# Attention with keys on the partitions: softmax maxima from a one-pass product, fp32 values on half-arrays, division after the value product

**Profile.** The page is one execution under the profiler, slowest core; times in us unless marked ns, Lnnn a source line. Parts: engine busy times, 40 slices in busy tenths (PEclk is TensorE's granted clock), DMA queues, the critical chain, the costliest instruction groups (busy, mean ns, idle before and its releaser), DMA issues.

```text
span 824.1 us, 16289 instructions
## 1 busy us (share of the span) xinstructions
PE 782.6 (95%) x5176; PEld 696.5 (85%) x5176; DVE 596.9 (72%) x1351; ACT 516.2 (63%) x1376; POOL 363.9 (44%) x420
## 2 busy tenths in 40 slices
PE   9889989999899998999998899999999999999997
PEld 6569979889798897989987788888788888888886
DVE  3799999999999999999898845353366665445333
ACT  2579989988898898999998733232223333233322
POOL 3277887978879787897786200000000000000000
PEclk9999999999999999999999999999999999999999
DMA  9400101001001010010100110000000000000000
GB/s 297 150 1 2 60 2 44 16 0 58 0 4 54 0 58 0 0 58 1 59 2 21 56 73 1 1 0 0 1 1 1 0 1 1 1 27 25 0 26 26
DMA packets 12430, 23.21 MB, mean 28 GB/s; under 512 B 1952, under 2 KB 9760, under 8 KB 12128
## 3 DMA queue, kind: packets, MB, share of 16 engines
q1 hardware_dynamic: 12240, 22.30, 7.9%
q10 hardware_dynamic: 144, 0.33, 0.1%
HBM read 17.38 MB, written 2.10 MB: 24 GB/s over the span
## 4 chain that ended last, share of the span: by engine, by line
PE 59%; DVE 17%; issue 12%; ACT 11%; DVEq 0%; POOL 0%; ACTq 0%; POOLq 0%
PE ps L75 16%; PE ps L76 16%; PE ps L77 16%; PE ps L273 5%; ACT E L642 4%; DVE negmax L889 4%; DVE PT_lo L790 2%; ACT PT_hi L587 2%; DVE QT_lo L790 2%; DVE usum L909 2%; ACT usum L587 1%; ACT sprod L587 1%; DVE rtmp L920 1%; PE ps L402 1%; PE ps L400 1%
## 5 line engine op out<-in xcount | busy, mean ns | idle before, releaser
L1173 POOL TENSOR_TENSOR E<-E,rinv 128x512 f32<-128x512 f32 x128 | 133.5, 1043 | 43.8 <-DVE rinv L895 43.7
L1047 DVE SCALAR_TENSOR_TENSOR htmp<-ps,silu 128x512 f32<-128x512 f32 x64 | 44.3, 691 | 137.9 <-PE ps L77 128.7
L1221 POOL TENSOR_TENSOR mrstd<-mvare,half 128x4 f32<-128x4 f32 x12 | 16.0, 1332 | 272.8 <-DVE mvare L1024 272.8
L587 ACT ACTIVATE H_hi<-htmp 128x512 fp32r<-128x512 f32 x80 | 50.6, 633 | 126.8 <-DVE htmp L1047 126.8
L642 ACT ACTIVATE E<-ps,negmax 128x256 f32<-128x256 f32 x256 | 119.1, 477 | 8.5 <-DVE negmax L889 7.7
L751 ACT ACTIVATE silu<-ps 128x512 f32<-128x512 f32 x80 | 47.8, 598 | 103.2 <-PE ps L77 103.2
L273 PE MATMUL ps<-ident,E 128*128 128x128 f32 x512 | 78.8, 276 | 28.7 <-DVE PT_lo L790 28.4
L790 DVE TENSOR_TENSOR PT_lo<-ps,PT_hi 128x512 fp32r<-128x512 f32 x128 | 87.4, 683 | 9.9 <-ACT PT_hi L587 7.0
L587 ACT ACTIVATE PT_hi<-ps 128x512 fp32r<-128x512 f32 x128 | 77.2, 603 | 24.3 <-PE ps L273 23.2
L273 PEld LDWEIGHTS ps<-ident,E 128*128 128x128 f32 x512 | 56.6, 141 | 39.6 <-issue 39.1
L889 DVE TENSOR_REDUCE negmax<-ps 128x2 f32<-128x512 f32 x128 | 84.6, 682 | 4.5 <-PE ps L77 3.0
(11 more groups left out here) (172 smaller groups left out, 2425.5 us busy)
## 6 DMA issues: line engine op xcount, KB each, us to landing
basis_s<-in_basis SPq DMA_DIRECT2D x8, 768.0 KB, 4.6
Wn<-rows_s SPq DMA_DIRECT2D x8, 384.0 KB, 3.1
wo_s<-in_wo SPq DMA_DIRECT2D x1, 2048.0 KB, 15.2
out_x<-X SPq DMA_DIRECT2D x4, 512.0 KB, 2.9
wqb_s<-in_wqb SPq DMA_DIRECT2D x2, 768.0 KB, 7.0
X<-in_x SPq DMA_DIRECT2D x1, 1536.0 KB, 19.1
wconv_s<-in_w_conv SPq DMA_DIRECT2D x1, 1024.0 KB, 4.7
X<-in_x SPq DMA_DIRECT2D x2, 256.0 KB, 4.7
```

The costliest lines, as they stand in the source:

```text
L587: return act.activation(dst, src, ACT.Copy, **kw)
L1173: pool.tensor_tensor(e, e, rinv[:, s % 2, 2 * i:2 * i + 2].unsqueeze(2).broadcast_to([P, 2, SEQ]), ALU.mult).then_inc(norm_done, 1)
```

**Starting point.**

| what | before |
|---|---|
| profiled execution: its own time / its span | 826.2 us / 824.1 us |
| granted TensorE clock, mean of the span | 0.998 |
| PE (TensorE) busy | 782.6 us (95%), 5176 matmul records |
| DVE (VectorE) busy | 596.9 us (72%) |
| ACT (ScalarE) busy | 516.2 us (63%) |
| POOL (GpSimd) busy | 363.9 us (44%) |
| first scores / last output product of attention | 45.9 us / about 461 us |
| smallest medians from issue to landing of a transfer | 2.9 us (out_x), 3.1 us (Wn), 3.7 us (ident) |
| `ctrl_s`, 9 KB, right behind the 768 KB of `basis_s` | 4.4 us |

**Computes.**

```python
def _L0_attn_a_ref(hidden_states, ...):                 # B=8, S=256
    q_latent = _layernorm(hidden_states @ q_a_w.T, q_a_ln_w, q_a_ln_b)
    q_nope = (q_latent @ q_b_w.T).reshape(B, S, N_HEADS, D_NOPE)
    q_rope = (q_latent @ q_rope_w.T).reshape(B, S, N_HEADS, D_ROPE)
    kv_mixed = hidden_states @ kv_a_w.T
    kv_latent, k_rope = (kv_mixed[..., :KV_LORA], kv_mixed[..., KV_LORA:])
    kv_latent = _layernorm(kv_latent, kv_a_ln_w, kv_a_ln_b)
    kv_dec = (kv_latent @ kv_b_w.T).reshape(B, S, N_HEADS, D_NOPE + D_V)
    k_nope, v = (kv_dec[..., :D_NOPE], kv_dec[..., D_NOPE:])
    ...
    scores = jnp.einsum('bqhd,bkhd->bhqk', q, k) * scale
    probs = jax.nn.softmax(scores, axis=-1)
    attn = jnp.einsum('bhqk,bkhd->bqhd', probs, v)
    return attn.reshape(B, S, N_HEADS * D_V) @ o_w.T
x = x + _L0_attn_a_ref(_layernorm(x, axis=-1), ...)
x = x + _L0_ffn_ref(_layernorm(x, axis=-1), ...)
x = x + _L0_attn_b_ref(_layernorm(x, axis=-1), ...)
x = x + _L0_ffn_ref(_layernorm(x, axis=-1), ...)
```

**Modification.**

- The scores are made twice. `row_scores` makes them with queries on the partitions in one pass, high parts only, and VectorE takes the negated maximum of each row. SyncE writes these maxima, 128 values in each transfer, into row 63 of the high part of the turned queries `QT`. `key_scores` makes the scores with keys on the partitions in three passes; the maximum is subtracted in the product, because row 63 of the keys is 1.
- The constant row takes the place of the last latent value. The latent is centred, so this value is minus the sum of the others; it is folded into the weights of keys and values, with the layer norm's scale and bias.
- The exponential comes out with keys on the partitions, unnormalised, and is used as it is: no turning, no split, no division of it. `values` runs once for two steps, in plain fp32 with 512 columns, the even heads on one half of the array's columns and the odd heads on the other. Its row 63 is the row sum.
- For each two steps the sums go out of `usum` by transfer to 64 partitions, VectorE takes the reciprocal, it goes to DRAM and comes back spread over 64 partitions, and GpSimd multiplies U.
- The fold of the output weights moves from the prologue into the first four steps. The loop over the sequences is unrolled.

```diff
-            def scores(t, s, i):
-                ...
-                for j in range(2):
-                    last = f32r_matmul3(pe, S[:, i, j * SEQ:(j + 1) * SEQ], QT[0][:, 2 * s + j, rows],
-                                        QT[1][:, 2 * s + j, rows], kT[0][:, keys], kT[1][:, keys], True, True)
-            def turn_probs(t, s, i):
-                ...
+            def row_scores(n, i):
+                ...
+                if 2 * n + i > 0:
+                    pe.wait_ge(max_done, 2 * n + i)
                 for j in range(2):
+                    last = pe.matmul(S1[:, j * SEQ:(j + 1) * SEQ], lhsT=QT[0][:, 2 * s + j, i * P:(i + 1) * P],
+                                     rhs=kT[0][:, b % 2, :], start=True, stop=True)
+                last.then_inc(s1_full, 1)
+            def key_scores(n, k):
+                b, s = divmod(n, PAIRS)
+                pe.wait_ge(qT_lo, 8 * b + 2 * (s // 2) + 2)
+                pe.wait_ge(row_set[n % 2], 64 * (n // 2 + 1))
+                if n > 0:
+                    pe.wait_ge(exp_done, 2 * n + k - 1)
+                ...
+                f32r_matmul3(pe, ST[k], kT[0][:, b % 2, keys], kT[1][:, b % 2, keys], q_hi, q_lo, True, True) \
+                    .then_inc(st_full, 1)
+            def values(m):
+                pe.wait_ge(exp_done, 4 * m + 4)
+                if m > 0:
+                    pe.wait_ge(u_copied, m)
                 for k in range(TT):
                     for j in range(2):
-                        pe.matmul(U[:, cols], lhsT=cs[:, k, :], rhs=PT[0][:, s % 2, 2 * k + j, :],
-                                  start=k == 0, stop=False, skip_group_check=True)
-                        last = pe.matmul(U[0:KVL, cols], lhsT=cs[:, k, 0:KVL], rhs=PT[1][:, s % 2, 2 * k + j, :],
-                                         start=False, stop=k == TT - 1, skip_group_check=True)
+                        last = pe.matmul(U[j * KVL:(j + 1) * KVL, :], lhsT=zkn[:, (m // 4) % 3, k, 0:KVL],
+                                         rhs=E[:, m % 2, k, j, :, :].rearrange("p e q -> p (e q)"),
+                                         start=k == 0, stop=k == TT - 1, skip_group_check=True)
...
+            def step(n):                                    # TensorE
+                ...
+                if n + 1 < LAST:
+                    row_scores(n + 1, 0)
+                if n < PAIRS // 2:
+                    join_output(2 * n)
+                if n + LEAD < LAST:
+                    query(t, s + LEAD)
+                if n + 1 < LAST:
+                    row_scores(n + 1, 1)
+                ...
+                if n % 2 == 0 and 0 <= n // 2 - 1 < GROUPS:
+                    values(n // 2 - 1)
+                if n % 2 == 1 and 0 <= (n - 5) // 2 < GROUPS:
+                    output((n - 5) // 2)
+                if n < LAST:
+                    key_scores(n, 0)
+                    key_scores(n, 1)
+                ...
+            def exps(n, k):                                 # ScalarE
+                act.wait_ge(st_full, 2 * n + k + 1)
+                ...
+                act.activation(E[:, m % 2, k, :, n % 2, :], ST[k].rearrange("p (j q) -> p j q", j=2), ACT.Exp) \
+                    .then_inc(exp_done, 1)
+            def u_copy(m):                                  # ScalarE
+                ...
+                copy(usum[:, m % 2, :], U).then_inc(u_copied, 1)
+            def inverse(m):                                 # VectorE
+                dve.wait_ge(r_in, 32 * (m + 1))
+                ...
+                dve.reciprocal(rinv[:, m % 2, :], rsum[:, m % 2, :]).then_inc(r_inv, 1)
+            def normalise(m):                               # GpSimd
+                pool.wait_ge(r_set[m % 2], 32 * (m // 2 + 1))
+                pool.tensor_tensor(usum[:, m % 2, :], usum[:, m % 2, :], rB[:, m % 2, :], ALU.mult).then_inc(un_done, 1)
...
+            def max_rows(n, i):                             # SyncE
+                s = n % PAIRS
+                sp.wait_ge(max_done, 2 * n + i + 1)
+                for j in range(2):
+                    sp.dma_start(QT[0][SPARE:KVL, 2 * s + j, i * P:(i + 1) * P].bitcast(F32),
+                                 negmax[:, n % 2, i, j:j + 1].bitcast(F32)).then_inc(row_set[n % 2], 16)
+            def sums_in(m):
+                sp.wait_ge(u_copied, m + 1)
+                ...
+                    sp.dma_start(rsum[j * KVL:(j + 1) * KVL, m % 2, :], usum[row:row + 1, m % 2, :]).then_inc(r_in, 16)
+            def inverses_out(m):
+                sp.wait_ge(r_inv, m + 1)
+                ...
+                sp.dma_start(rdram[m % 2].rearrange("(p e) -> p e", e=8), rinv[:, m % 2, :]).then_inc(r_kept, 16)
+            def inverses_spread(m):
+                sp.wait_ge(r_kept, 16 * (m + 1))
+                ...
+                for j in range(2):
+                    sp.dma_start(rB[j * KVL:(j + 1) * KVL, m % 2, :],
+                                 rdram[m % 2:m % 2 + 1, j * 2 * SEQ:(j + 1) * 2 * SEQ].broadcast_to([KVL, 2 * SEQ])) \
+                        .then_inc(r_set[m % 2], 16)
+            for n in range(LAST + 4):
+                if n % 2 == 0 and 0 <= (n - 4) // 2 < GROUPS:
+                    inverses_spread((n - 4) // 2)
+                if n + 1 < LAST:
+                    max_rows(n + 1, 0)
+                    max_rows(n + 1, 1)
+                if n % 2 == 1 and 0 <= (n - 3) // 2 < GROUPS:
+                    inverses_out((n - 3) // 2)
+                if n % 2 == 0 and 0 <= (n - 2) // 2 < GROUPS:
+                    sums_in((n - 2) // 2)
+                ...
```

More of the change, by code:

```diff
@@ L54 @@
 LAST = NB * PAIRS
+GROUPS = LAST // 2
+SPARE = KVL - 1
 class Step:
@@ L100, in build @@
         scratch = one(top, "scratch", [P, CT])
+        xnm = one(top, "xnm", [P, CT, HID])
+        mst6, mmv = one(top, "mst6", [P, CT, 6]), one(top, "mmv", [P, CT, 2])
+        mvare, mrstd = one(top, "mvare", [P, CT]), one(top, "mrstd", [P, CT])
         early = ExitStack()
@@ L128, in build @@
         ql2 = one(attn, "ql2", [P, SEQ], F32R)
+        kT = pair(attn, "kT", [P, 2, SEQ])
+        zq = one(attn, "zq", [P, TT, QL])
+        xn = one(attn, "xn", [P, TT, HID])
+        Bo = pair(attn, "Bo", [P, PAIRS, HID])
+        Qt = one(attn, "Qt", [P, 2, G4, P])
+        rtmp = one(attn, "rtmp", [P, G4, ROPE])
+        zkn = one(attn, "zkn", [P, 3, TT, P])
         raw = ExitStack()
@@ L133, in build @@
         wa_s = one(raw, "wa_s", [P, KT, QL + P])
+        wvb = one(raw, "wvb", [P, NH, KVL])
         raw.close()
[L135 to L140, removed]
+        E = one(attn, "E", [P, 2, TT, 2, 2, SEQ])
+        usum = one(attn, "usum", [P, 2, 2 * SEQ])
+        rB = one(attn, "rB", [P, 2, 2 * SEQ])
+        Us = pair(attn, "Us", [P, 2, 2 * SEQ])
         basis_s = one(attn, "basis_s", [P, TAPS, HID])
@@ L174, in build @@
         Cx = pair(top, "Cx", [P, KT, CONV])
-        S = ps[:, 0:2, :]
-        ET, U, O, Q, QTp, F = (ps[:, 2 + i, :] for i in range(6))
+        S1, ST0, ST1, U, O, Q, QTp, F = (ps[:, i, :] for i in range(8))
+        ST = (ST0, ST1)
         mXT, mG, mUP, mO = (ps[:, 2 * i:2 * i + 2, :] for i in range(4))
@@ L278, in keep_warm @@
                 for _ in range(count):
[L279 to L291, removed]
+                    pe.matmul(O[:, 0:SEQ], lhsT=QT[0][:, 0, 0:P], rhs=QT[0][:, 0, :], start=True, stop=True)
             def join_query(g, first, count):
@@ L336, in turn_k @@
                 for i in range(TT):
-                    last = turn(F[:, i * P:(i + 1) * P], zkn[:, i, :])
+                    last = turn(F[:, i * P:(i + 1) * P], zkn[:, (t.b + dj) % 3, i, :])
                 last.then_inc(f_full, 1)
@@ new lines, in values, with output @@
+                last.then_inc(u_full, 1)
+            def output(m):
+                b, g = divmod(m, GROUPS // NB)
+                pe.wait_ge(us_lo, m + 1)
+                if m == 0:
+                    pe.wait_ge(bo_lo, PAIRS)
+                if g == 0 and b > 0:
+                    pe.wait_ge(x_added, b)
+                for e in range(2):
+                    p = 2 * g + e
+                    for i in range(TT):
+                        rows = slice(e * SEQ + i * P, e * SEQ + (i + 1) * P)
+                        last = f32r_matmul3(pe, O[:, i * HID:(i + 1) * HID], Us[0][:, m % 2, rows], Us[1][:, m % 2, rows],
+                                            Bo[0][:, p, :], Bo[1][:, p, :], p == 0 and i == 0, p == PAIRS - 1)
@@ L433, in turn_unit @@
                 last.then_inc(sw_turned, 1)
[L435 to L452, removed]
-                        output(t, s)
-                    if 1 <= n <= LAST:
-                        turn_probs(t, s, 1)
-                    if s == 3 and least + 1 < NB:
-                        turn_q(t, 1)
-                    if s == 4 and least + 2 < NB:
-                        turn_x(t, 2)
-                    if n + LEAD - 1 < LAST:
-                        turn_query(t, s + LEAD - 1)
```

(217 more changed lines are left out.)

408 lines of the change are left out of this document (132 added, 276 removed).

**Estimate beforehand.** In attention, TensorE's rate and short waits for the probabilities' low parts were taken to share the bound. From 826.7 us, less 45 for the steps, plus 6 for the drain, came 788 us, range 768 to 822.

**Effect.** Change in run time: +4.3%.

The changed kernel took 862.59 us (median of 4 runs, 856.94 to 867.8) against 826.83 us before (median of 4 runs, 826.17 to 827.2): 1.0432 times as long, 95% interval 1.0362 to 1.0502. It is slower by about 36 us where 788 us were forecast. The profiled execution is the quickest of the four, 856.94 us with a span of 855.1 us, 31.0 us longer than the span of before. The granted clock of TensorE, as a mean of the span, was 0.969 in that execution and 0.964, 0.956 and 0.952 in the ones of 860.64, 864.54 and 867.8 us. The times rise as the clock falls.

What follows compares the result with a forecast made beforehand.

Steps and rivals of the forecast that it cites:

- the 64 steps of attention: Attention: steps of about 5.75 us instead of 6.5 us, saving 0.7 x 64 = 45 us.
- the prologue is even: Start of the kernel, before attention: the change neither adds nor saves time there.
- TensorE does 0.4 us less per step: Attention steps: turns and value passes lost against products and fp32 values gained, minus 0.4 us of about 6.0.
- The price of the half-arrays: Value products in attention: alternating halves overlap, 0.125 us per 256-column record, so values cost about 1.0 us per step.
- The price of eight turns: Attention steps: TensorE loses eight turns, 0.9 us per step, with four turns taking about 0.45 us.
- TensorE's waits mostly vanish, since the other engines have little to do: Attention steps: other engines fall to 4 us or less of work, so waits of about 0.4 us per step mostly vanish.
- the drain costs 6 us: Behind the last attention step: three transfers in a row, about 3 us each, give back some 6 us.
- The rest of the span, forecast as untouched: Everything outside attention's steps, prologue and drain: no change in time.
- The strongest case against: Attention steps: slow SyncE transfers make key_scores wait for maxima, steps last 7 us, kernel near 865 us; slower had chance 0.15.

Runs made afterwards that it cites:

- the kernel with everything moved: Changed kernel with folds early, output two steps later, first tap products one step later, and unread filling products added: 833.73 us, 1.0089 times the kernel before.

**Why the prediction was wrong: TensorE's work per step fell as forecast, but its idle time rose, and the start was not even.**

Forecast were 788 us from 826.7 us; measured were 862.6 us. The main cause of the slower time is the start: in the profiled executions the first three-pass scores came at 68.5 us instead of 45.9, 22.6 of the 31.0 us between the spans. The main part of the miss is another one. The forecast was 39 us less and the profiled span is 31.0 us longer, 70 us apart. Of these the 64 steps of attention are some 50, since they were to save 45 us and took 4.5 us more; the start is 22.6.

- **Step "the prologue is even": wrong, and the main cause of the loss.** It was judged by the amount of work, since the fold of the output weights leaves the prologue, and not by where the new folds stand in the engines' lists. TensorE waited 7.45 us for the fold of the second half of the key weights, which GpSimd reached only behind the normalisation of the latents, and 10.2 us for maxima that VectorE had queued behind the fold of the value weights. GpSimd had sat idle for 16.9 us before that. With nothing but these folds moved ahead in GpSimd's list the kernel took 848.4 us, 14.2 us less, and the first scores came 10.0 us earlier. 12.6 us of the late start were left. From 20 to 40 us the granted clock stood at 0.50 there, the lower level of 1.2 GHz, where the kernel before ran at 1.00, which is 2.4 GHz; the same row of products, the latents and most of the folded queries, took 16.9 us instead of 10.6. Some of the rest is work that now stands ahead of the first three-pass scores: one-pass scores, a query product and a piece of the output fold.
- **Step "TensorE does 0.4 us less per step": right.** In 295 us of the middle of attention it was busy 279.4 us before, with steps of 6.48 us, and 266.3 us after, with steps of 6.35 us: 6.14 and 5.73 us per step, the expected difference. The price of the half-arrays was right too: 0.23 us per record of 512 columns where a full-width fp32 record takes 0.43. The price of eight turns, 0.9 us, was a little high; four turns stand 0.38 to 0.44 us from the next start.
- **Step "TensorE's waits mostly vanish, since the other engines have little to do": wrong.** The work of the others did fall below 4 us per step as forecast, to 31.0, 28.7 and 24.8 of 50 us, and TensorE's idle time still rose from 0.34 to 0.62 us per step (15.6 and 28.7 us of 295). What holds it is not how full an engine is but the length of two chains and the order of the lists. One chain runs from the value product over the sums, the reciprocal, three transfers, the division and the split to the output product; TensorE waited 20.8 us of 295 for its end. The other runs through ScalarE, which at the first step of each sequence waits for a transfer of spline data ahead of exponentials that are ready. With the output two steps later the first wait fell to nothing, the second rose from 5.1 to 15.2 us, and the kernel took 854.6 us; with the spline products one step later the second fell to nothing, the first rose to 28.4 us, and the kernel took 860.7 us. Taking away one chain uncovered the other, and taking away both uncovered short waits. With the folds early and the output later TensorE was idle for 18.5 of 295 us and a step took 6.19 us (837.4 us in all); with the spline products later as well and 30 filling products it was idle for 18.6 us, a step took 6.17 us, and the kernel took 833.7 us, still 0.9% over the kernel before. That is 0.39 us of idle time per step, against 0.34 before the change, so the steps save 0.30 us and not 0.7. What sets this rest was not tested.
- **Step "the drain costs 6 us": too large.** It cost 1.1 us, 19.2 us from the last scores to the FFN's first product instead of 18.1; the three transfers in a row run in part beside the turning of the FFN's weights, and TensorE waits 5.7 us for what follows them. But the last seven steps took 5.1 us and the first eight 5.6 us longer. In the last seven TensorE's waits grew from 4.7 to 11.2 us and its clock fell from 1.00 to 0.93. In the first four the fold of the output weights now stands in TensorE's list, 32 records at 0.23 us or 7.5 us at full clock. It was moved, not removed, and the sum for the steps had no term for it. The rest of the span, forecast as untouched, took 2.8 us longer; why is open.
- **The strongest case against, 865 us because the scores wait for their maxima on a slow queue: the time is near, the reason did not occur.** The transfers of maxima cost 0.6 us to issue and land after 2.0 us, and TensorE never waited for these transfers in the middle of attention. A time that fits does not show its mechanism.

The clock is a part of the loss that was not settled. The Trainium skill, TensorE: Matmul & The Clock Gate, What's actually happening, puts it so that "the default state is throttled, and activity releases the throttle". The trace agrees in part: the clock fell to 0.5 during or behind each long stop, and after a stop of 1.85 us inside attention as well, where a 512-column pass then took 0.43 us from start to start instead of 0.23. But in the kernel with everything moved it also stood at 0.50 from 20 to 30 us, with the profile showing TensorE busy throughout, on the products that fold the key weights and then on unread ones. The kernel before made the same folds at full clock, behind another warm-up. Filling the stops with unread products brought the median from 862.6 to 856.4 us and the median clock of the span from 0.960 to 0.975, with ranges of time that overlap. The four runs of the changed kernel point the same way: they took 856.9, 860.6, 864.5 and 867.8 us at 0.969, 0.964, 0.956 and 0.952. That ties the time to the clock and does not show which drives which. The same prologue reached the first scores at 68.5 us in one profiled execution and at 75.6 us in another. What brings the clock down at the start, and what it costs in all, stays open.

**What to carry to other kernels.**

A change that adds setup work must be placed, not only summed: look in each engine's list at what stands behind the new work, and who waits for that. Before counting a bottleneck engine's idle time as a gain, follow the new chains through the lists step by step, since engines that are half idle can still hold it through order and latency, and one such wait often covers a second. After moving a wait, count the engine's whole idle time and not the wait that is gone: here it fell from 28.7 to 21.4 us of 295 with the wait of 20.8 us gone, and at 18.5 us taking away the next long wait changed nothing.

**What the runs showed of the hardware that was not expected.**

- Transfers of 128 values of 4 bytes each, from 128 partitions into one, cost 0.6 us to issue and 2.0 us to land, less than the 4.4 us of a small transfer behind a large one on the same queue before.
- The granted clock of TensorE can be 0.50 over 10 us in which the profile shows it busy without a break (20 to 30 us of the kernel with everything moved). The same row of products took 10.6 us at 1.00 and 16.9 us where the clock stood at 0.50 for most of it.
- GpSimd's product over 128 x 1024 elements took 2.34 us, so that the fold of the value weights cost 6.7 us where it stood.
